# Attention over nodes moved from its own stage into the rounds of the scores pass

## The diff under test

`linear_attention` is deleted, and its instructions stand in `edge_scores`. Rounds 0 to 4 carry the projection of k, four pieces a round. The maxima come after round 5 on VectorE, the exponentials after round 7 on ScalarE. Rounds 8 to 19 carry two node tiles each: transposes, v projection (`front`) and outer product (`back`). Banks 6 and 7 serve this work, so the numbers rotate over banks 4 and 5. The copies out of the banks are all on ScalarE, which also copies the operands to a fixed place first (`take_tile`). The weights that `linear_attention` loaded for later stages are now loaded in `attention_sums` and `gated_mix`; some buffers are aliased to make room.

```diff
+FIRST, SHIFT, SECOND = 5, 3, NT // 2
+FEWEST = {UN: 2, RING: FIRST + SHIFT + SECOND + 2}
...
         def numbers(u):
-            return banks[UN + u % UN][:, 0:G * P]
+            return banks[UN + u % 2][:, 0:G * P]
...
             @block.scalar
+                def take_tile(t):
+                    act.wait_ge(front_made, t + 1)
+                    nc.scalar.activation(x_tile[:, 0], kT[:, :, bass.ds(t * P, P)], ACT.Copy).then_inc(tiled, 1)
+                    nc.scalar.activation(x_tile[:, 1], m.xT[:, :, bass.ds(t * P, P)], ACT.Copy).then_inc(tiled, 1)
+                def keep_front(t, u):
+                    act.wait_ge(front_made, t + 2)
+                    act.wait_ge(back_made, t + 1)
+                    nc.scalar.activation(ekv[:, u], banks[6][:], ACT.Copy).then_inc(ekv_kept, 1)
...
             @block.tensor
                 def spread_out(r, u):
-                    pe.wait_ge(hots, r * RING + (u + 1))
+                    pe.wait_ge(hots, r * RING + (u + 1 + UN - 2))
                     nc.tensor.matmul(numbers(u), ...).then_inc(spread, 1)
...
+                def project(n, j):
+                    pe.wait_ge(w_loaded, 32)
+                    pe.wait_ge(kT_kept, n * 4 + (j + 1))
+                    for f in range(FT):
+                        mm = nc.tensor.matmul(banks[6 + j % 2][:, 0:CW], wk[:, f, j % 2 * P:(j % 2 + 1) * P], ...)
+                    mm.then_inc(product, 1)
+                def front(t):
+                    pe.wait_ge(tiled, 2 * t + 2)
+                    pe.wait_ge(ekv_kept, t + 1)
+                    for c in range(FT):
+                        nc.tensor.transpose(banks[6][:, c * P:(c + 1) * P], x_tile[:, 0, c], m.ident[:])
+                    for f in range(FT):
+                        mm = nc.tensor.matmul(banks[6][:, F:2 * F], x_tile[:, 1, f], wv[:, f], ...)
+                    mm.then_inc(front_made, 1)
+                def back(t, u):
+                    pe.wait_ge(ekv_kept, t + 2)
+                    for c in range(FT):
+                        mm = nc.tensor.matmul(banks[7][:, c * P:(c + 1) * P], ekv[:, u, ...], ekv[:, u, ...], ...)
+                    mm.then_inc(back_made, 1)
+                def step(r, u):
+                    ...
-                with pe.Fori(0, last) as r:
+                with pe.Fori(0, FIRST) as r:
                     for u in range(RING):
-                        ...
+                        step(r, u)
+                        if u % 2:
+                            project(r, u // 2)
+                with pe.Fori(FIRST, FIRST + SHIFT) as r:
+                    for u in range(RING):
+                        step(r, u)
+                with pe.Fori(0, SECOND) as n:
+                    for u in range(RING):
+                        step(n + (FIRST + SHIFT), u)
+                        if u in (1, 5):
+                            front(n * 2 + u // 4)
+                        if u in (4, 7):
+                            back(n * 2 + u // 7, u // 7)
...
             @block.vector
+                with dve.Fori(0, FIRST + 1) as r:
+                    for u in range(RING):
+                        score(r, u, True)
+                dve.wait_ge(kT_kept, 2 + 4 * FIRST)
+                for c in range(FT):
+                    nc.vector.tensor_reduce(top[:, c:c + 1], kT[:, c, 0:N], AX.X, ALU.max, negate=True).then_inc(shift, 1)
+                with dve.Fori(FIRST + 1, last) as r:
+                    for u in range(RING):
+                        score(r, u, True)
...
-def linear_attention(nc, a, m, banks):
-    ...
```

More of the change, by code:

```diff
@@ L257, in constants @@
         number = st.sb("number", [NT, STEPS])
-        begun = st.sb("begun", [NT, STEPS])
+        begun = m.rows[0:NT].rearrange("p t f -> p (t f)")[:, 0:STEPS]
         columns = st.sb("columns", [NT, 2])
@@ L346, in _ @@
                         c(nc.vector.tensor_scalar(m.rounds[:, 2 * k + j:2 * k + j + 1], ends[:, NT - 1:NT],
-                                                  float(many - 1 - j * many), None, ALU.add))
+                                                  float(many - 1 - j * many), float((FEWEST[many] - j) * many), ALU.add, ALU.max))
                     c(nc.vector.tensor_scalar(m.rounds[:, 2 * k:2 * k + 2], m.rounds[:, 2 * k:2 * k + 2], many.bit_length() - 1, None, ALU.arith_shift_right))
@@ L356, in _ @@
                 c(nc.vector.tensor_copy(columns[:], banks[4][0:NT, 0:2]))
-                c(nc.vector.tensor_scalar(begun[:], number[:], columns[:, 0:1], None, ALU.is_ge))
+                c(nc.vector.tensor_scalar(begun, number[:], columns[:, 0:1], None, ALU.is_ge))
                 dve.sem_inc(tables, 1)
@@ L421, in last_round @@
     at = 3 if many == RING else 1
-    return eng.value_load(m.rounds[0:1, at:at + 1], min_val=1, max_val=STEPS // many - 1)
+    return eng.value_load(m.rounds[0:1, at:at + 1], min_val=FEWEST[many] - 1, max_val=STEPS // many - 1)
 def rounds_of(eng, m, many=UN):
     at = 2 if many == RING else 0
-    return eng.value_load(m.rounds[0:1, at:at + 1], min_val=NT // many, max_val=STEPS // many)
+    return eng.value_load(m.rounds[0:1, at:at + 1], min_val=FEWEST[many], max_val=STEPS // many)
 def edge_scores(nc, a, m, banks):
@@ L442, in edge_scores @@
         dot = st.sb("dot", [P, 2, G, HEADS])
+        wk, wv = (m.vec[:, 2 * k:2 * k + 2] for k in range(2))
+        x_tile = wk.rearrange("p f n -> p (f n)").rearrange("p (k f n) -> p k f n", k=2, f=FT)
+        ekv = m.vec[:, 4:8].rearrange("p (u k) f -> p u (k f)", u=2)
+        top = st.sb("top", [P, FT])
+        again = st.sb("again", [P, NT])
+        total = st.sb("total", [P, FT])
+        kT = m.rows[:].rearrange("p t f -> p (t f)").rearrange("p (f n) -> p f n", f=FT)
         freed, reduced, index, spread, hots, k_made, scored = (
             st.sem(x) for x in ("freed", "reduced", "index", "spread", "hots", "k_made", "scored"))
+        (w_loaded, product, kT_kept, shift, exps, own, spread_in, spread_root, front_made, ekv_kept, back_made) = (
+            st.sem(x) for x in ("w_loaded", "product", "kT_kept", "shift", "exps", "own", "spread_in", "spread_root",
+                                "front_made", "ekv_kept", "back_made"))
+        tiled = st.sem("tiled")
+        steps_saved = st.sem("steps_saved")
         k_loaded, gathers, seen = st.sem("k_loaded"), st.sem("gathers"), st.sem("seen")
@@ L459, in _ @@
                 sp.dma_start(k[:], m.d_k.rearrange("(t p) f -> p t f", p=P)).then_inc(k_loaded, 16)
+                sp.dma_start(wk, a["mix_wk"]).then_inc(w_loaded, 16)
+                sp.dma_start(wv, a["mix_wv"]).then_inc(w_loaded, 16)
+                sp.dma_start(m.d_steps, m.steps).then_inc(steps_saved, 16)
                 rounds = rounds_of(sp, m, RING)
@@ L475, in _ @@
                     sp.sem_inc(seen, 1)
+                sp.wait_ge(steps_saved, 16)
             @block.scalar
@@ L479, in _ @@
                 act.sem_inc(freed, RING)
-                with act.Fori(0, rounds_of(act, m, RING)) as r:
-                    for u in range(RING):
[L482 to L485, removed]
+                act.sem_inc(kT_kept, FT)
+                act.sem_inc(ekv_kept, 1)
@@ new lines, in sources @@
+                def sources(r, u):
+                    s = act.snap(r * RING + u)
+                    t, i = step_at(act, m, s)
+                    act.wait_ge(freed, s + 1)
+                    nc.scalar.activation(ix[:, u * G:(u + 1) * G], m.src[:, bass.ds(i, G)], ACT.Copy).then_inc(index, 1)
+                def take_tile(t):
+                    act.wait_ge(front_made, t + 1)
+                    nc.scalar.activation(x_tile[:, 0], kT[:, :, bass.ds(t * P, P)], ACT.Copy).then_inc(tiled, 1)
+                    nc.scalar.activation(x_tile[:, 1], m.xT[:, :, bass.ds(t * P, P)], ACT.Copy).then_inc(tiled, 1)
@@ new lines, in keep_front @@
+                def keep_front(t, u):
[3 more added lines that the diff above has]
+                for u in range(RING):
+                    sources(0, u)
+                with act.Fori(0, FIRST) as n:
+                    for u in range(RING):
+                        sources(n + 1, u)
+                        if u % 2:
+                            j = u // 2
+                            act.wait_ge(product, n * 4 + (j + 1))
+                            nc.scalar.activation(kT[:, j % 2, bass.ds((n * 2 + j // 2) * CW, CW)], banks[6 + j % 2][:, 0:CW], ACT.Copy).then_inc(kT_kept, 1)
@@ new lines, in _ @@
+                with act.Fori(FIRST + 1, FIRST + SHIFT) as r:
+                    for u in range(RING):
+                        sources(r, u)
+                for c in range(FT):
+                    act.wait_ge(shift, c + 1)
+                    nc.scalar.activation(kT[:, c, 0:N], kT[:, c, 0:N], ACT.Exp, bias=top[:, c:c + 1],
+                                         accum_out=total[:, c:c + 1]).then_inc(exps, 1)
+                for u in range(RING):
+                    sources(FIRST + SHIFT, u)
@@ new lines, in _ @@
```

(194 more changed lines are left out.)

## The computation

```python
# edge scores: e = <q[src], k[dst]> per head, softmax over the edges of each dst
q = (feat @ Wq.T + bq).reshape(n, H, D)
k = (feat @ Wk.T + bk).reshape(n, H, D)
v = (feat @ Wv.T + bv).reshape(n, H, D)
e = jnp.einsum('ehd,ehd->eh', q[src], k[dst]) * scale
m = jax.ops.segment_max(e, dst, num_segments=n)
ex = jnp.exp(e - m[dst])
...
# attention over nodes, on the same normalized features x
qkv = (x @ Wqkv).reshape(b, n, 3, h, d)
q, k, v = (qkv[:, :, 0], qkv[:, :, 1], qkv[:, :, 2])
k = jax.nn.softmax(k, axis=1)                    # over the nodes
context = jnp.einsum('bnhd,bnhv->bhdv', k, v)
out = jnp.einsum('bnhd,bhdv->bnhv', q, context).reshape(b, n, c)
```

## Where the time went without the edit

| what | value |
|---|---|
| time, median of 3 runs | 3674.84 us (3665.31 to 3687.53) |
| the profiled execution's own time | 3675.79 us |
| its span | 3674.0 us |
| granted TensorE clock, whole span | 0.903 |
| scores pass, 300 to 400 us: busy | PE 69.6, DVE 77.7, ACT 8.2, POOL 74.9 us |
| the same: granted clock, DMA share | 0.78, 0.96 |
| first weight load of `linear_attention` issued | 1072.59 us |
| all matmuls and transposes of `linear_attention` (lines 954 to 988) | 24.0 + 1.2 + 10.0 + 27.2 + 15.3 + 0.6 = 78.3 us |
| its two maxima on VectorE (line 1026) | 3403 ns each |

### One profiled run, no edit

The page is one execution under the profiler, slowest core; times in us unless marked ns, Lnnn a source line. Parts: engine busy times, 40 slices in busy tenths (PEclk is TensorE's granted clock), DMA queues, the critical chain, the costliest instruction groups (busy, mean ns, idle before and its releaser), DMA issues. The chain is left out here.

```text
span 3674.0 us, 60201 instructions
## 1 busy us (share of the span) xinstructions
PE 2995.8 (82%) x12431; PEld 2273.2 (62%) x12432; DVE 2120.3 (58%) x3964; ACT 1158.1 (32%) x2543; POOL 1143.2 (31%) x1245
## 2 busy tenths in 40 slices
PE   3767666638888699999988999999968886648978
PEld 2644333325557377777767888888856655535567
DVE  6367777768852544345225666666668846881221
ACT  1000000038862233333330000000079846643212
POOL 3177777601110100000005555555500006720033
PEclk9877778769997799999999999999979998979979
DMA  1599999936650100000006666666600000005234
GB/s 47 174 307 308 314 313 306 285 121 201 200 156 1 70 1 1 8 8 8 1 8 196 191 188 190 191 188 192 187 29 0 1 21 0 1 1 207 86 128 137
DMA packets 223965, 456.50 MB, mean 124 GB/s; under 512 B 30076, under 2 KB 113476, under 8 KB 222460
## 3 DMA queue, kind: packets, MB, share of 16 engines
q1 hardware_dynamic: 162814, 262.19, 22.5%
q0 software_dynamic: 61056, 193.06, 17.3%
HBM read 365.80 MB, written 90.33 MB: 124 GB/s over the span
## 5 line engine op out<-in xcount | busy, mean ns | idle before, releaser
L1650 PE MATMUL bank<-conv_w,conv_eT 128*128 128x256 f32 x2520 | 578.2, 379 | 0.0
L1650 PEld LDWEIGHTS bank<-conv_w,conv_eT 128*128 128x128 f32 x2520 | 478.8, 190 | 65.1
L1591 POOL DMA_INDIRECT conv_h<-table_h,conv_ix x424 | 422.7, 997 | 306.6 <-ACT conv_ix L1580 222.6
L517 PE MATMUL bank<-scores_k,scores_hotT 128*128 x864 | 332.9, 523 | 148.5 <-DVE scores_hotT L547 145.1
L495 POOL DMA_INDIRECT x<-table_qv,scores_ix x324 | 307.3, 949 | 248.5 <-ACT scores_ix L485 161.5
L517 PEld LDWEIGHTS bank<-scores_k,scores_hotT 128*128 128x128 f32 x864 | 196.0, 251 | 257.3 <-issue 233.1
L1387 ACT ACTIVATE area<-bank,nodes_bi,nodes_sc 128x320 f32<-128x320 f32 x320 | 197.8, 618 | 373.1 <-PE bank L1304 373.1
L906 PE MATMUL bank<-attend_pv,attend_hot 128*128 128x260 f32 x848 | 236.2, 403 | 56.6 <-POOL attend_pv L840 31.5
L1534 DVE SCALAR_TENSOR_TENSOR x<-bank,nodes_w,x 128x256 f32<-128x256 f32 x200 | 96.7, 484 | 319.9 <-PE bank L1313 319.9
L1580 ACT ACTIVATE conv_ix<-src 128x2 int32 x212 | 43.5, 205 | 698.3 <-DVE conv_msg L1617 683.0
L906 PEld LDWEIGHTS bank<-attend_pv,attend_hot 128*128 128x128 f32 x848 | 145.1, 190 | 147.7 <-issue 83.4
(11 more groups left out here) (438 smaller groups left out, 5364.0 us busy)
## 6 DMA issues: line engine op xcount, KB each, us to landing
conv_eT<-in_edges SPq DMA_DIRECT2D x212, 384.0 KB, 3.2
attend_v<-edge_v SPq DMA_DIRECT2D x212, 256.0 KB, 3.0
edge_v<-x SPq DMA_DIRECT2D x162, 256.0 KB, 4.6
edge_v<-scores_qv SPq DMA_DIRECT2D x54, 256.0 KB
hidden_rows<-rows SPq DMA_DIRECT2D x25, 512.0 KB, 4.1
top_wd<-in_top_wd SPq DMA_DIRECT2D x8, 1024.0 KB, 11.9
conv_h<-table_h,conv_ix POOLq DMA_INDIRECT x424, 3.3
x<-in_x SPq DMA_DIRECT2D x2, 3200.0 KB, 12.8
```

What stands on the lines that cost most here:

```text
L517: mm = nc.tensor.matmul(banks[u % UN][:, g * F:(g + 1) * F], hotT[:, u % UN, g * P:(g + 1) * P], k[:, bass.ds(t, 1), :].rearrange("p t f - ...
L1591: nc.gpsimd.indirect_dma_start(out=h[:, u, g, :], out_offset=None, in_=m.d_h, in_offset=bass.IndirectOffsetOnAxis(ap=ix[:, u * G + g:u * G ...
L1650: mm = nc.tensor.matmul(banks[u][:, g * F:(g + 1) * F], eT[:, u, g, c], w[:, c], start=c == 0, stop=c == EC - 1)
```

## On the chip

The edit cost 8.4% of the run time.

The changed kernel takes 3984.73 us (median of 10, 3973.95 to 4002.62) against 3679.91 us of the kernel before beside it: a ratio of 1.0838, interval 1.0811 to 1.0864. It is slower by 305 us; the forecast was 3790 us, and the range ended at 3890.

What follows compares the result with a forecast made beforehand. Two close limits in the scores pass: VectorE at 2.2 of 2.5 us a step, DMA engines 96% busy. 3675 - 85 (removed stage) + 205 (serial loop) is near 3795; predicted 3790 us, 3690 to 3890 in 8 cases of 10.

Steps and rivals of the forecast that it cites:

- The removed stage: Context stage, from first weight load at 1072.6 us to last scaling at 1158.0 us, goes: about 85 us less.
- Its work costs little inside the rounds: Roughly 78 us of context matmuls, plus copies, fill TensorE's waits after key matmuls; two 3.4 us maxima stall VectorE once.
- The 2.2 us a step: Scores pass: VectorE multiplies, makes a one-hot, reduces and adds for 2.2 us of each 2.5 us step.
- The serial loop: Scores pass: with two banks, product, one-hot, spread and keys become a serial loop one step long.
- The price of the loop: Scores pass: a step takes 3.45 us against 2.5, 205 us more over 216 steps.
- The handovers: Serial step: about 0.17 us to reach TensorE, spread with weight load 0.4, about 0.15 back to VectorE.
- The clock: Serial step: keys 1.13 us at full clock, 2.07 at low, 1.54 on average; a lower clock would add time.
- The other side: Scores pass: added matmuls keep the clock full, latencies overlap, 2.7 us a step, 3632 us; faster by over 0.5%: 0.12.

## Review

### Why the direction was right and the size wrong

**The main cause of the outcome.** The forecast was 3790 us, slower than the kernel before; the changed kernel took 3985 us. The change lets the destination numbers rotate over two banks instead of four. The matmul that spreads the numbers for step s+3 stands ahead of the key matmuls of step s in TensorE's list, and now must wait until the one-hot of step s+1 has read its bank. That one-hot is made after the product of step s-1, which needs the keys of step s-1. So product, one-hot, spread and keys run one after another, once per step. A step grew from 2.5 to 4.4 us and the pass of 216 steps from 540.0 to 950.8 us; the removed stage gave back 85.6. With the two banks alone in the kernel before, the time went from 3673 to 4115 us. With the keys put ahead of the spread in the changed kernel, it was 3579 us instead of 3985. The second run needs the same banks and does the same work, so what cost the time is the place of the waiting matmul in an in-order list: behind the keys it waits for the one-hot that the next keys need anyway, and the loop spans two steps. With both edits in the kernel before, two banks and the keys first, and its context stage left in place, the time was 3681.09 us against 3680.79: two banks with this order take no longer than four with the old one (ratio 1.0001, interval 0.9977 to 1.0026).

**The removed stage: about 85 us.** Right: 85.6 us between the sums stage and `gated_mix`.

**Its work costs little inside the rounds.** Right. With the keys first, the pass holding all of it takes 546.0 us against 540.0, and the two maxima alone are 6.8 us of VectorE. The added matmuls were not even paid in full on TensorE: it was busy 394.1 us of that pass against 372.6 before, as the granted clock was 0.90 and not 0.78 and the key matmuls took 280.5 us instead of 332.9. The 2.2 us a step that the prediction gave VectorE is too much (416.6 us busy over 216 steps are 1.93); it entered no sum.

**The serial loop.** Right: product, one-hot, spread and keys, once per step, found from the order of the calls and the waits. That the added matmuls and copies are what slows the rounds is excluded by the first two of these runs: the loss came without them, and went away with them in place.

**The price of the loop: the step that failed.** The prediction put a step at 3.45 us (its terms add up to 3.43), 205 us more for the pass; it measured 4.42 us (950.8 over 215 steps) and 411 us. Two parts of that term were too small. Here are the links in a step of the changed kernel whose keys ran at the full clock:

```profile
636.31 0.69 DVE L669 TENSOR_TENSOR scores_qk<-x,bank 128x512 f32<-128x512 f32 x1 [2.33 <-PE bank L579]
637.08 0.48 DVE L662 TENSOR_SCALAR scores_hotT<-bank,node 128x256 f32<-128x256 f32 x1
...
637.94 0.28 PE L571 MATMUL bank<-lines,pick 128*128 x1 [1.06 <-DVE scores_hotT L662]
...
638.57 1.13 PE L579 MATMUL bank<-scores_k,scores_hotT 128*128 x4 [0.35 <-issue]
...
639.90 0.69 DVE L669 TENSOR_TENSOR scores_qk<-x,bank 128x512 f32<-128x512 f32 x1 [1.37 <-PE bank L579]
```

- The handovers, the larger part. This step took 3.59 us, where the sum of the prediction for the full clock gave 3.0. Product 0.69, one-hot 0.48 and keys 1.13 us were right. But VectorE was idle for 0.08 us between product and one-hot (0.28 in another step, 0.16 on average) where 0 was put; from the end of the one-hot to the spread it took 0.38 us where 0.17 was put; from the start of the spread to the keys 0.63 where about 0.4 was put, weight load included; and 0.20 back to the product where 0.15 was put, for which no row was given. The 0.17 was read at key matmuls that wait for the one-hot; the spread needs longer after the same one-hot, and why was not isolated. The 0.35 us of issue time between spread and keys did not show before, because the keys waited for the one-hot then. With the average idle time of VectorE the four are about 0.65 us a step, an estimate from these numbers.
- The clock. The keys were put at the 1.54 us that they took on average before. They took 1.81 (391.4 us over 216 steps), because the granted clock in the pass fell from 0.78 to 0.61: 0.27 us a step, some 58 us in the pass, an estimate. That a waiting TensorE would lose clock was named, but not in the sum. How much the clock weighs was measured in the kernel with two banks alone: a matmul of zeros in each gap raised the clock from 0.50 to 0.83, that is from the 1.2 GHz level throughout to 2.4 GHz for most of the pass, and took 112 us off, although it added work.

**The other side.** The strongest way to a faster time was a clock held full by the added matmuls, and latencies that overlap, at 2.7 us a step and 3632 us (40 us more in the pass make 3630). The added matmuls did lift the clock (0.61 against 0.50 with two banks alone) and cut the pass by 28 us, but nothing overlaps in a loop of one step: even the step at the full clock took 3.59 us.

**What was not in the sum.** `gated_mix` took 21.9 us less than before. In its first 42 us, the changed kernel had a clock of 1.00 where the kernel before had 0.52. In the other kernels the stage took 131.3 us (changed kernel, keys first), 134.2 (two banks alone), 134.2 (with the gaps filled) and 155.0 (two banks and keys first, without the moved stage), with clocks of 0.76, 0.67, 0.67 and 0.51 in the same stretch. So the stage took longer the lower the clock at its start, though at 0.52 and 0.51 it took 144.1 and 155.0 us; what sets that clock was not isolated. The sums stage was 9.9 us shorter and the stretch between the pass and that stage 7.9 us longer. Both come with the code of the change: they stand in the changed kernel with the keys first too (262.6 and 69.7 us), and in no kernel without the moved stage (274.0 to 274.3 and 61.6 to 61.8 us). Which line of it does so stays open.

**Left open.** Putting the keys first while keeping four banks was not run, and neither were four halves of the two banks for the numbers. The Trainium skill, page "PSUM — Partial Sum Buffer", section "PSUM bank collisions raise a hardware error", says that access by two engines must be guarded by bank and quadrant of partitions, not by address. Halves that alternate between the two banks would by that rule need the same wait again, while halves that give two neighbouring steps one bank might not; no run here shows either.

### What to carry to other kernels

When a change takes buffers from a rotation, write down what each instruction now waits for and what stands behind it in the same engine's list: a wait for a spare buffer that stands ahead of critical work makes that work wait too, and moving it behind the critical instruction may cost nothing. Here that exchange turned a change that was 8.4% slower into one 2.4% faster. In the kernel before with two banks it took the time from 4115 to 3681 us, which is that of four banks; with four banks it was not tried. Price a newly serial loop with every handover and issue gap as they appear when nothing hides them, and with the engine's clock at the activity that the loop leaves it.

### What the runs showed of the hardware

- In the pass with two banks alone TensorE was busy 528 of 981 us, and the granted clock was 0.50 in all of it, which is the 1.2 GHz level, so a step's keys took 2.07 us instead of the 1.13 at 2.4 GHz. A useless matmul of 384 columns in each gap raised the clock to 0.83 and made the kernel 112 us faster.
- A serial step cost more than the sum of its instructions: of the 4.75 us of one step of the changed kernel (from 954.93 us), instructions are 0.69 + 0.48 + 0.39 + 2.07 = 3.63 us, and 1.12 us are handovers and issue.
